# Attention kernel of two layers: x turned in a stage of its own, another order of score tiles, smaller tasks

## The diff under test

- x of each item is turned by PE transposes in a stage xr of its own; item 0's stands ahead of the score weights' stage sw. The score product (sc) is then 77 columns wide, adds into the same banks, and waits until the moments have been read from them. The score weights' buffer loses its second identity.
- The moments of x (st0) wait for xr, the assembly of the scores (as) for sc.
- The tiles are reordered: the first pair is two full tiles of 128 rows, the second holds the 64-row parts that the first had.
- Smaller tasks: the transposes of probabilities (tu) and the products with the values (pv) go by halves, the mask product (mk) stands apart from the energies (e), on VectorE em/es, dn/ri and m2/cn are apart, and the last turn (xt) is apart from the last product (ff).
- All orders are rewritten around this, with 1 warming product less ahead and fewer fills.

```diff
-WARM_UP = 9
+WARM_UP = 8
-TILES = [[(0, P, 0, P)], [(1, P, 0, OWN), (5, 0, OWN, OWN)], [(0, 0, 0, P)], [(1, 0, 0, P)], [(2, 0, 0, P)],
+TILES = [[(0, 0, 0, P)], [(1, 0, 0, P)], [(0, P, 0, P)], [(1, P, 0, OWN), (5, 0, OWN, OWN)], [(2, 0, 0, P)],
-EQUAL = [OWN, P, P, OWN]
+EQUAL = [P, OWN, P, OWN]
-ORDER_PE = [("fill", 1), ("sw", 0), ("sb", 0), ("sc", 0), ("fill", 1), ("mix", 0), ("sc", 1), ("kv", 0), ("sc", 2),
-            ("pt", 0), ("x1", 0), ("fill", 1), ("fill", 1), ("fill", 1), ("fill", 1), ("fill", 1), ("fill", 1),
-            ("sc", 3), ("pt", 1), ("nt", 0), ("x1", 1), ("vp", 0), ("pt", 2), ("kp", 0), ("x1", 2), ("pt", 3),
-            ("nt", 1), ("x1", 3), ("qp", 0), ("kp", 1), ("nt", 2), ("nt", 3), ("vp", 1), ("kp", 2), ("kp", 3)]
+ORDER_PE = [("xr", 0), ("sw", 0), ("xr", 1), ("sc", 0), ("sb", 0), ("mix", 0), ("xr", 2), ("sc", 1), ("kv", 0),
+            ("fill", 1), ("pt", 0), ("x1", 0), ("pt", 1), ("sc", 2), ("xr", 3), ("x1", 1), ("nt", 0), ("sc", 3),
+            ("pt", 2), ("kp", 0), ("vp", 0), ("pt", 3), ("x1", 2), ("nt", 1), ("x1", 3), ("qp", 0), ("kp", 1),
+            ("nt", 2), ("vp", 1), ("nt", 3), ("kp", 2), ("kp", 3)]
...
-                elif name == "sc":
+                elif name == "xr":
                     pe.wait_ge(ld_xT[i], 16)
                     if i == 0:
+                        pe.wait_ge(ident_ready, 1)
+                    elif i == 2:
                         pe.wait_ge(sw_sb, 1)
...
                     for j in range(IT):
                         for c in range(C):
-                            mm = pe.matmul(PS[:, x_bank(i, j), c * P:c * P + XW], xT[:, i, c, j * P:(j + 1) * P],
-                                           score_rhs[:, c * XW:(c + 1) * XW], start=(c == 0), stop=False, skip_group_check=True)
+                            mm = pe.matmul(x_region(i, j)[:, c], xT[:, i, c, j * P:(j + 1) * P], ident, is_transpose=True,
+                                           start=(c == 0), stop=False, skip_group_check=True)
+                    mm.then_inc(xr_ps, 1)
+                elif name == "sc":
+                    pe.wait_ge(sw_sb, 1)
+                    pe.wait_ge(mv_done, IT * (i + 1))
+                    for j in range(IT):
+                        for c in range(C):
+                            mm = pe.matmul(PS[:, x_bank(i, j), P:P + NK], xT[:, i, c, j * P:(j + 1) * P],
+                                           score_rhs[:, P + c * SCW:P + c * SCW + NK], start=False, stop=False, skip_group_check=True)
                     mm.then_inc(s0_ps, 1)
...
                     if n == 0:
                         pe.wait_ge(ld_out, 48)
-                        pe.wait_ge(at0_ready, 1)
+                        pe.wait_ge(at0_ready, 2)
...
-                elif kind == "e":
+                elif kind == "mk":
                     i = C * n + c
-                    if i == 0:
-                        pe.wait_ge(key_ready, C)
-                        pe.wait_ge(p_ready, NT - 1)
...
+                elif kind == "e":
+                    i = C * n + c
+                    pe.wait_ge(key_ready, C)
                     pe.wait_ge(zT_sb, n + 1)
...
-           ("wt", 1, 1), ("ff", 1), ("fill", 1), ("fill", 1), ("fill", 1), ("fill", 1), ("fill", 1), ("fill", 1),
+           ("fill", 1), ("wt", 1, 1), ("xt", 0), ("xt", 1), ("ff", 0), ("ff", 1), ("fill", 1), ("fill", 1), ("fill", 1),
```

More of the change, by code:

```diff
@@ L98 @@
 PAIRS = NT // 2
-EQUAL = [OWN, P, P, OWN]
+EQUAL = [P, OWN, P, OWN]
 O_HEADS = [(0, 1), (2, 3), (4, 7), (6, 5)]
-OUT_PARTS = {1: [(0, 0, OWN, 0, P, 0), (0, OWN, P, 0, OWN, 0)],
-             0: [(1, 0, P, 0, P, 0), (2, 0, P, 0, P, 1), (0, OWN, P, OWN, OWN, 3), (3, 0, P, 0, OWN, 2), (3, 0, OWN, OWN, OWN, 3)]}
+OUT_PARTS = {1: [(1, 0, OWN, 0, P, 0), (1, OWN, P, 0, OWN, 0)],
+             0: [(0, 0, P, 0, P, 0), (2, 0, P, 0, P, 1), (1, OWN, P, OWN, OWN, 3), (3, 0, P, 0, OWN, 2), (3, 0, OWN, OWN, OWN, 3)]}
 SUMS = SEGS * OWN
@@ L129 @@
-ORDER_DVE = [("sw", 0), ("sb", 0), ("st0", 0), ("mix", 0), ("as", 0), ("st0", 1), ("pn", 0), ("st0", 2), ("as", 1),
-             ("st1", 0), ("pn", 1), ("no", 0), ("st0", 3), ("as", 2), ("st1", 1), ("pn", 2), ("as", 3), ("pn", 3),
-             ("no", 1), ("st1", 2), ("st1", 3), ("no", 2), ("vo", 0), ("no", 3), ("vo", 1)]
-ORDER_ACT = [("sw", 0), ("ex", 0), ("kv", 0), ("pt", 0), ("ex", 1), ("no", 0), ("pt", 1), ("nt", 0), ("ex", 2),
-             ("pt", 2), ("ex", 3), ("no", 1), ("pt", 3), ("kh", 0), ("nt", 1), ("no", 2), ("qh", 0), ("no", 3),
-             ("nt", 2), ("kh", 1), ("nt", 3), ("kh", 2), ("kh", 3)]
@@ L137 @@
[L137 to L140, removed]
[5 rows of a table removed]
-           ("wt", 1, 1), ("ff", 1), ("fill", 1), ("fill", 1), ("fill", 1), ("fill", 1), ("fill", 1), ("fill", 1),
-           ("fill", 1), ("fill", 1), ("fill", 1)]
@@ L148 @@
-LOOP_DVE = [("mx", 0), ("mx", 1), ("vo", 2), ("tu", 0), ("rc", 0), ("vo", 3), ("mx", 2), ("tu", 1), ("mx", 3),
[5 rows of a table removed]
-LOOP_ACT = [("ex", 0), ("ex", 1), ("tu", 0), ("tu", 1), ("rr", 0), ("ex", 2), ("ex", 3), ("tu", 2), ("rr", 1),
[3 rows of a table removed]
+ORDER_PE = [("xr", 0), ("sw", 0), ("xr", 1), ("sc", 0), ("sb", 0), ("mix", 0), ("xr", 2), ("sc", 1), ("kv", 0),
[3 rows of a table added]
+ORDER_DVE = [("sw", 0), ("st0", 0), ("st0", 1), ("sb", 0), ("as", 0), ("mix", 0), ("pn", 0), ("as", 1), ("st0", 2),
+             ("pn", 1), ("st1", 0), ("as", 2), ("no", 0), ("st0", 3), ("pn", 2), ("as", 3), ("st1", 1), ("pn", 3),
+             ("no", 1), ("st1", 2), ("st1", 3), ("no", 2), ("vo", 0), ("no", 3), ("vo", 1)]
@@ new lines @@
+ORDER_ACT = [("sw", 0), ("ex", 0), ("pt", 0), ("ex", 1), ("kv", 0), ("pt", 1), ("no", 0), ("ex", 2), ("nt", 0),
+             ("ex", 3), ("pt", 2), ("no", 1), ("pt", 3), ("kh", 0), ("nt", 1), ("qh", 0), ("no", 2), ("kh", 1),
+             ("no", 3), ("nt", 2), ("nt", 3), ("kh", 2), ("kh", 3)]
+ORDER_POOL = [("r0", 0), ("r0", 1), ("r0", 2), ("r1", 0), ("r0", 3), ("r1", 1), ("gr", 0), ("kb", 0), ("r1", 2),
+              ("ma", 0), ("r1", 3), ("xo", 0), ("rw", 0), ("wf", 0), ("xo", 1), ("rw", 1), ("rw", 2), ("kb", 1),
+              ("lp", 0), ("rw", 3), ("lp", 1)]
@@ L158 @@
+LOOP_PE = [("fill", 1), ("sc", 0), ("fill", 1), ("vp", 2), ("vp", 3), ("tu", 0, 0), ("tu", 0, 1), ("sc", 1),
[9 rows of a table added]
+           ("fill", 1), ("fill", 1), ("fill", 1)]
+LOOP_DVE = [("mx", 0), ("mx", 1), ("vo", 2), ("rc", 0), ("tu", 0), ("vo", 3), ("mx", 2), ("mx", 3), ("tu", 1),
[7 rows of a table added]
+LOOP_ACT = [("ex", 0), ("ex", 1), ("tu", 0), ("rr", 0), ("tu", 1), ("ex", 2), ("ex", 3), ("tu", 2), ("tu", 3),
[3 rows of a table added]
             ("rx", 1, 0), ("rx", 1, 1), ("x3", 0), ("x3", 1)]
@@ L169, in two_layers @@
         PS = ctx.enter_context(nc.psum_tensor("PS", [P, 8, 512], F32))
-        score_rhs = sb("score_rhs", [P, 2 * XW])
+        score_rhs = sb("score_rhs", [P, P + C * SCW])
         ident = score_rhs[:, 0:P]
@@ L285, in two_layers @@
             "st1_done", "mv1_done", "ve1_done", "rs1_done", "neg_done", "shift_done"))
-        s0_ps, s0_asm, s0_max, p0_ready, p0_rec, pT_ps, pT_sb, x1_ps = (sem(n) for n in (
-            "s0_ps", "s0_asm", "s0_max", "p0_ready", "p0_rec", "pT_ps", "pT_sb", "x1_ps"))
+        xr_ps, s0_ps, s0_asm, s0_max, p0_ready, p0_rec, pT_ps, pT_sb, x1_ps = (sem(n) for n in (
+            "xr_ps", "s0_ps", "s0_asm", "s0_max", "p0_ready", "p0_rec", "pT_ps", "pT_sb", "x1_ps"))
         n_first, n_second, nT_ps, nT_sb, pn_ready = (sem(n) for n in ("n_first", "n_second", "nT_ps", "nT_sb", "pn_ready"))
@@ L391, in _ @@
             select(ident, [[-1, P]], 0, 1, ALU.not_equal, 1.0).then_inc(ident_ready, 1)
-            far = score_rhs[:, 2 * XW - P:2 * XW]
-            select(far, [[-1, P]], 0, 1, ALU.not_equal, 1.0).then_inc(ident_ready, 1)
             pool.wait_ge(ident_ready, 1)
@@ L526, in stage @@
                 elif name == "st0":
-                    dve.wait_ge(s0_ps, i + 1)
+                    dve.wait_ge(xr_ps, i + 1)
                     moments(lambda j: x_region(i, j), stats, mv, IT * i, IT, st_done, mv_done, IT * i)
@@ L530, in stage @@
                 elif name == "as":
+                    dve.wait_ge(s0_ps, i + 1)
                     dve.wait_ge(rs_done, i + 1)
@@ L623, in post @@
                         add_out(n, 1)
+                elif kind == "m2":
                     dve.wait_ge(x2_ready, 2 * (n + 1))
                     last_moments("m2", n)
+                elif kind == "cn":
+                    dve.wait_ge(mv2_done, LAST_NORMS.index(("m2", n)) + 1)
                     dve.tensor_scalar(cen[:, q, :], xo[:, q, :], mv2[:, LAST_NORMS.index(("m2", n)), 0:1], None,
                                       ALU.subtract).then_inc(cen_ready, 1)
-                elif kind == "e":
+                elif kind in ("em", "es"):
                     i = C * n + c
+                    energies = PS[:, e_banks(i), 0:EW // 2].rearrange("p a (h k) -> p a h k", k=NK)
+                    if kind == "es":
```

(56 more changed lines are left out.)

## The program it belongs to

```python
x = x + cross_attention(layernorm(x), ctx, W, b)         # softmax((n W^T + b) ctx^T) ctx, one head
x = x + self_attention(layernorm(x), ...)                # 8 heads of 32, queries/keys/values from the first
                                                         # D / 2**e columns in segment e of 4, o_w cut likewise
x = x + cross_attention_16_heads(ctx, ctx, layernorm(x), mask)
x = x + ffn(layernorm(x))                                # x W^T + sums of column groups @ disha
```

## The kernel as it stood

| | |
|---|---|
| time, median of 3 runs | 84.88 us (84.73 to 84.89) |
| the profiled execution: its time | 85.12 us |
| its span, slowest core (0 and 5) | 83.3 us |
| spans of the 8 cores | 81.8 to 83.3 us |
| busy: TensorE / VectorE / ScalarE / GpSimd | 90% / 64% / 49% / 31% |
| chain that ended last: TensorE / VectorE / ScalarE / issue | 66% / 18% / 8% / 4% |

### One profiled run, no edit

The page is one execution under the profiler, slowest core; times in us unless marked ns, Lnnn a source line. Parts: engine busy times, 40 slices in busy tenths (PEclk is TensorE's granted clock), DMA queues, the critical chain, the costliest instruction groups (busy, mean ns, idle before and its releaser), DMA issues.

```text
span 83.3 us, 1692 instructions; the slowest of 8 cores (81.8 to 83.3 us)
## 1 busy us (share of the span) xinstructions
PE 74.7 (90%) x609; PEld 51.2 (61%) x609; DVE 53.7 (64%) x147; ACT 40.6 (49%) x102; POOL 26.0 (31%) x60
## 2 busy tenths in 40 slices
PE   4999999799799999789699978977999999989793
PEld 1369798577297986426467547456677564756650
DVE  1120279879939641107699389898699975995670
ACT  1511005236756877611938857449755344375220
POOL 6950031441997699500010150075100020000220
DMA  1988977783100012000000000000000000000003
GB/s 28 275 128 281 348 140 69 214 345 55 9 5 13 0 33 65 0 0 0 0 0 8 0 4 0 8 0 0 0 0 8 0 0 0 0 0 0 8 0 125
DMA packets 3927, 4.52 MB, mean 54 GB/s; under 512 B 1778, under 2 KB 2895, under 8 KB 3919
## 3 DMA queue, kind: packets, MB, share of 16 engines
q1 hardware_dynamic: 3631, 4.33, 20.1%
q10 hardware_dynamic: 288, 0.09, 0.7%
HBM read 3.87 MB, written 0.26 MB: 50 GB/s over the span
## 4 chain that ended last, share of the span: by engine, by line
PE 66%; DVE 18%; ACT 8%; issue 4%; POOL 1%; DVEq 0%
PE PS L841 8%; DVE neg_max L582 7%; PE PS L890 6%; PE PS L849 4%; PE PS L996 4%; PE PS L1019 4%; PE PS L983 4%; PE PS L904 3%; ACT probs L776 3%; PE PS L1099 3%; PE PS L1075 3%; PE PS L944 3%; DVE probsT L600 2%; PE PS L1084 2%; PE PS L1138 2%
## 5 line engine op out<-in xcount | busy, mean ns | idle before, releaser
L386 POOL TENSOR_TENSOR rstd<-ve,half_neg 128x2 f32<-128x2 f32 (+1 forms) x12 | 7.9, 659 | 35.2 <-DVE ve L686 24.5
L582 DVE TENSOR_REDUCE neg_max<-PS 128x1 f32<-128x1024 f32 (+1 forms) x8 | 9.7, 1217 | 4.7 <-PE PS L983 4.7
L776 ACT ACTIVATE probs<-PS,neg_max 128x1024 f32<-128x1024 f32 (+1 forms) x8 | 8.9, 1114 | 4.9 <-DVE neg_max L582 4.9
L841 PE MATMUL PS<-warm 128*128 128x512 bf16 x28 | 9.2, 469 | 2.2 <-DVE warm L506 1.2
L512 DVE BATCH_NORM_STATS2 stats<-PS 128x6 f32<-128x256 f32 x18 | 6.9, 422 | 3.0 <-PE PS L890 1.5
L996 PE MATMUL PS<-score_rhs,probs 128*128 128x128 f32 (+1 forms) x64 | 8.2, 271 | 0.6 <-ACT probs L776 0.6
L996 PEld LDWEIGHTS PS<-score_rhs,probs 128*128 128x128 f32 (+1 forms) x64 | 6.7, 140 | 3.3 <-issue 1.8
L841 PEld LDWEIGHTS PS<-warm 128*128 128x128 bf16 x28 | 3.1, 114 | 6.4 <-issue 2.2
L785 ACT ACTIVATE probsT<-PS 128x512 f32<-128x512 f32 (+1 forms) x8 | 4.5, 564 | 4.5 <-PE PS L996 4.5
L890 PE MATMUL PS<-score_rhs,xT 128*128 128x206 f32 x32 | 6.4, 343 | 0.1
L1019 PE MATMUL PS<-probsT,values 128*32 128x64 f32 (+1 forms) x160 | 4.4, 249 | 1.7 <-DVE probsT L600 1.6
(11 more groups left out here) (134 smaller groups left out, 148.9 us busy)
## 6 DMA issues: line engine op xcount, KB each, us to landing
xT<-in_xT SPq DMA_DIRECT2D x4, 256.0 KB, 5.4
w_qkv<-in_w_qkv SPq DMA_DIRECT2D x1, 832.0 KB, 9.6
w_o<-in_w_o SPq DMA_DIRECT2D x1, 512.0 KB, 12.0
w_out<-in_w_out SPq DMA_DIRECT2D x1, 512.0 KB, 12.4
w<-in_w SPq DMA_DIRECT2D x1, 256.0 KB, 3.1
out<-res SPq DMA_DIRECT2D x2, 128.0 KB, 1.7
qT<-qT SPq DMA_DIRECT2D x1, 144.0 KB, 2.4
v_b<-in_v_b SPq DMA_DIRECT2D x1, 128.0 KB, 9.4
```

Source lines behind the costliest of these rows:

```text
L386: return pool.tensor_tensor(dst, src, half_neg[:, 0:n], ALU.pow)
L582: dve.tensor_reduce(neg_max[0:m, t:t + 1], PS[0:m, s_banks(t), :].rearrange("p b k -> p (b k)"), X_AXIS, ALU.max, negate=True).then_inc(s_ ...
L776: act.activation(probs[0:m, t % 4, :], PS[0:m, s_banks(t), :].rearrange("p b k -> p (b k)"), ACT.Exp, bias=neg_max[0:m, t:t + 1], accum_ou ...
L841: pe.matmul(PS[:, bank, :], warm[:, 0:P], warm[:, :], start=True, stop=True)
```

## Measured

The edit cost 2.9% of the run time.

The changed kernel takes 87.42 us (median of 4 executions, 86.81 to 87.94) against 84.88 us before: ratio 1.0293, 95% interval 1.0201 to 1.0385. It is slower, where 83.4 us was forecast. Its executions scatter over 1.1 us; those of before over 0.4 us. Of the 2.5 us, 0.3 lie outside the span from first to last instruction: time less the slowest core's span is 2.04 to 2.16 us in all 36 executions of the changed kernel and its variants, and 1.67 to 1.87 in 21 of the kernel before; the cause is open.

A forecast was written before the change was run, and what follows sets the result against it. Bound by a chain across TensorE, VectorE, GpSimd and ScalarE up to the first score tiles, then by VectorE and TensorE in turn. 84.9 - 1.2 (start) - 0.2 (first pair) - 0.4 (finer tasks) + 0.3 (tail) = 83.4 us; 8 in 10 between 82.3 and 85.0.

The forecast's parts named there:

- full first pair: First pair of score tiles: two full tiles take 1.19 us instead of 1.90, partly paid back by the 64-row pair; counted 0.2 us.
- finer tasks: After the start: mask products leave the energies' path and VectorE fills gaps, a gain of 0.4 us.
- x turned first: Start: moments and power run beside the score weights, so item 0's assembly starts near 11 us, some 1.2 us early.
- The strongest way to slower: Start: one warming product less and a 1.5 us wait for x keep TensorE's clock low; 85.4 us, slower given 0.22.
- The delay of the second layer: Part of the slower case: work of pair 1 delays the second layer, within its 85.4 us; slower given 0.22.
- 1.2 us of the gain reaches the first scores: Start to first scores: with TensorE and VectorE nearly full from about 20 us, 1.2 us of the earlier start arrives.
- Tail: End of the kernel: the two turns now stand ahead of both last products, which costs 0.3 us.

## Afterwards

### Why the prediction was wrong

The forecast was 83.4 us, 1.5 faster; the kernel takes 87.42 us, 2.5 slower.

**Main cause: at the start TensorE has two warming products fewer (8 instead of 10) and two waits for x, so its clock is low for longer on some cores, and the slowest of eight cores is the time.** The turn of item 0 now stands ahead of the score weights and waits for a load; the turn of item 1 stands ahead of the first score product and waits for another. The kernel before with only this start (8 warming products and no fill, weights behind item 0's x, first score product behind item 1's) takes 1.0249 times as long (1.0167 to 1.0331), the change 1.0293. On its slowest core the two parts of the score weights took 1.99 and 1.32 us; on the slowest of before they took 1.83 and 0.82. In the changed kernel, 3 more warming products and 6 fills in the waits bring the time from 87.42 to 85.97 us and the scatter from 1.1 to 0.3 us, with both waits still in the program.

The missing warming products and the waits were not taken apart by a run of their own; the traces say this much. The second part of the weights ran wholly at the lower level (1.32 us instead of 0.73) on 12 of 40 profiled cores of the five kernels with 8 warming products, on none of 24 with 11, and on none of the 8 of before, with 10. Two of the twelve had no wait behind the warming products, and others waited up to 1.51 us. So this long low stretch goes with the missing warming products, and whether a wait adds to it is open. The other loss, a core at full rate that falls back, followed waits: with 11 warming products one core still waited 1.50 us for item 1's x, then had the clock at 0.50 until past 30 us and took 90.7 us.

**Second cause: GpSimd's new order.** The mask rows (2.31 us) and a small copy now stand ahead of item 3's norm factors. With that swap undone on top of the fills the kernel takes 84.75 us, 1.2 less, and is 0.28% faster than before (0.11% to 0.44%). The two remedies together give back 1.45 + 1.2 = 2.65 us, and the slowdown was 2.5.

**What is left between this best variant and the forecast.** By the forecast the kernel should have been 1.5 us faster than before; with both remedies it is 0.2. Its slowest core starts the first score product at 9.64 us, where the slowest of before had 8.41: 1.2 us are lost to the waits themselves and the fills. From there to the end it takes 73.1 us instead of 74.9, a gain of 1.8 from overlap, full first pair and finer tasks together. And 0.3 us more than before lie outside the span.

Point by point:

- *x turned first: moments and power run beside the weights, the assembly starts near 11 us, 1.2 early.* This step failed. The assembly started at 10.29 us on core 1 and 10.68 on core 0, but at 12.34 us on core 2, no earlier than the 12.18 before. I took core 0 of before, one of its two slowest, and added one median landing time. The loads land from core to core between below 4.7 and 6.2 us for item 0, and up to 8.3 us for item 1, whose turn stands ahead of the first score product; that landing the sum left out. It also left out the bias: with moments and power done, the assembly still waited until 0.88 us behind the end of the score product (11.46 to 12.34 us on the slowest core) for the bias product, now last, and its copy. And it put four transposes at 0.55 us, which took 0.66 at the higher level and 1.12 at the lower.
- *The strongest way to slower, 85.4 us: one warming product less and a wait of about 1.5 us leave TensorE longer at the lower clock.* The right mechanism, given a chance of 0.22, and mis-sized. The warming products were two fewer, the waits for item 0's x ran from none to 1.61 us, and the worst of eight cores pays: weights of 1.83 and 1.32 us where another core of the same execution had 1.01 and 0.73, and on a third core a granted clock of 0.54 after the wait of 1.61 us. The delay of the second layer that belonged to this rival did not come (41.7 us instead of 42.1 from the first score tile to the last uT).
- *1.2 us of the gain reaches the first scores.* It did not: on the slowest core the first score tile starts at 37.64 us instead of 36.08. From its first score product a core has only 0.4 us less to go (27.3 instead of 27.7). With the mask rows moved back it is 25.9 to 26.0, a gain of 1.7. The overlap was worth more than I thought, and a queue that I did not look at kept 1.3 of it.
- *First pair of full tiles and finer tasks, 0.6 together.* Mis-sized slightly: from the first score tile to the last uT (the transposed input of the last products) 41.7 instead of 42.1 us, 0.4. No run separates the two.
- *Tail, two turns ahead of both last products, costs 0.3.* The size agrees: uT to the end 5.4 instead of 5.1 us.

### What to carry to other kernels

A wait put ahead of the first real work of TensorE, and warming products taken away there, can cost more than their length: look at the idle time behind the warming products, and at where each core's load lands, not at the median of one core. The metric is the slowest core, so a change that widens the spread loses even where most cores gain; look at the spans by core of every execution before reading a chain. When a chain is shortened on two engines, go through the list of every third engine for a long task that now stands ahead of a short one; moving 2.6 us of work by one place was worth 1.2 us here. And where one input of a step comes early, look for its other inputs: here a bias of 0.6 us of TensorE became the last.

### What the runs showed of the hardware

- On some cores that had the full rate and then waited (0.5 to 1.7 us), the clock fell up to 3 us after the wait, with TensorE nearly always busy again; on others it did not (a core of the changed kernel waited 1.20 us, one of the kernel with the mask rows late 1.62, and both kept the full rate). Where it fell, it stayed at 0.50 for 15 to 20 us on some cores, although TensorE was busy 10.00 of 10.00 us on one of them (20 to 30 us, with the weights ahead of the turn). On others it came back sooner: one core of the changed kernel had it back by 12.5 us and took 84.4 us, not 90.6. What decides is open.
- Falls to a mean clock of 0.905 or less over a core's span came in 12 of the 32 executions of the variants of the changed kernel (also in one of the ten with fills and mask rows late, 88.73 us with two cores at 0.88), and in none of 21 of the kernel before.
- Four f32 transposes of 128x128 took 0.66 us on cores at the higher level and 1.12 us on cores at the lower.
- The clock column does not show the low rate from the start of the kernel: in the changed kernel it reads 1.00 on the core whose weights take 1.83 instead of 1.01 us.
- The same section of the Trainium skill's "TensorE: Matmul & The Clock Gate" puts the level down to how busy TensorE has been recently. The falls after a wait agree; the stretch from 20 to 30 us at 0.50 with TensorE busy 10.00 of 10.00 us does not, and the measurement decides.
